# Graph messages: gathered rows copied and multiplied per group of four slots, not per octet of eight

## The diff under test

ScalarE's copy and GpSimd's product are issued once per group of four slots (half the columns each). TensorE signals the end of each group's gather, not of the octet's, and the counts that are waited for are adapted. VectorE still works by octet: it waits for the product of the octet's last group, and now also names the gather's semaphore.

```diff
             def multiply(m):
-                u, of = m % 2, len(octet(m)) * GROUP
-                pool.wait_ge(S["got_copied"], m + 1)
+                u = m % 2
                 wait(pool, S["added"], m - 1)
-                nc.gpsimd.tensor_tensor(prod[:, u, 0:of, :], got[:, u, 0:of, 0:EMB], got[:, u, 0:of, EMB:2 * EMB], ALU.mult).then_inc(S["prod_made"], 1)
+                for i, n in enumerate(octet(m)):
+                    mine = slice(GROUP * i, GROUP * i + GROUP)
+                    pool.wait_ge(S["got_copied"], n + 1)
+                    nc.gpsimd.tensor_tensor(prod[:, u, mine, :], got[:, u, mine, 0:EMB], got[:, u, mine, EMB:2 * EMB], ALU.mult).then_inc(S["prod_made"], 1)
...
             def copy_got(m):
-                u, of = m % 2, len(octet(m)) * GROUP
-                act.wait_ge(S["got_done"], m + 1)
-                wait(act, S["prod_made"], m - 1)
-                nc.scalar.activation(by_group(got[:, u, 0:of, :]), got_ps(m)[:, :, :, AW:GW], ACT.Copy).then_inc(S["got_copied"], 1)
+                u = m % 2
+                wait(act, S["prod_made"], 2 * (m - 1))
+                for i, n in enumerate(octet(m)):
+                    act.wait_ge(S["got_done"], n + 1)
+                    nc.scalar.activation(got[:, u, GROUP * i:GROUP * i + GROUP, :], got_ps(m)[:, i, :, AW:GW], ACT.Copy).then_inc(S["got_copied"], 1)
...
-                last.then_inc(S["got_done"], 1)
+                    last.then_inc(S["got_done"], 1)
...
-                dve.wait_ge(S["prod_made"], m + 1)
+                dve.wait_ge(S["prod_made"], octet(m)[-1] + 1)
+                dve.wait_ge(S["got_done"], octet(m)[-1] + 1)
                 V.tensor_reduce(adcw_ps(m)[:, 0, 0:of], prod[:, v, 0:of, :], AX.X, ALU.add).then_inc(S["added"], 1)
```

## The computation

```python
gate = silu(edge_attr @ W1.T + b1) @ W2.T + b2
ei = emb[atom_z[src]]
ej = emb[atom_z[dst]]
adapt_logit = sum(ei * (ej @ adaptW.T), axis=-1, keepdims=True)
gate = gate + adapt_logit
msg = gate * h[dst] * (cw * mj)[:, None]
agg = segment_sum(msg, src, num_segments=N)
```

## Baseline

| | |
|---|---|
| median of 3 runs | 1814.83 us (1812.93 to 1816.22) |
| the profiled execution, its span | 1812.0 us, 1810.3 us |
| first and last product of the message stage (L675), 163 of them | start at 1353.9 and 1762.2 us |
| busy between 1400 and 1790 us | PE 321.0, DVE 341.6, ACT 232.7, POOL 237.2 of 390 us |
| granted TensorE clock there, DMA share | 0.97, 0.75 |
| mean of one, VectorE L1442, L1444, L1446, L1449, L1458 | 426, 174, 554, 571, 558 ns |
| mean of one, POOL L675, L681 (whole octet) | 729, 904 ns |
| mean of one, ACT L793, L800, L806 (whole octet) | 597, 504, 539 ns |
| gathers in the trace begin at | 1600.61, 1603.05, 1605.62, 1608.06 us |

### Profiler output for the unedited kernel

How to read it: one execution, slowest core, us unless ns; L and a number is a source line. 1 busy time by engine, 2 the same in 40 slices (tenths; PEclk the granted TensorE clock), 3 DMA queues, 4 the chain that set the end, 5 groups by cost and what they waited for, 6 DMA issues and landing times. The chain is left out here.

```text
span 1810.3 us, 63984 instructions
## 1 busy us (share of the span) xinstructions
PE 1380.6 (76%) x21084; PEld 1154.3 (64%) x21084; DVE 1498.4 (83%) x6467; ACT 1127.5 (62%) x2282; POOL 1141.6 (63%) x1191
## 2 busy tenths in 40 slices
PE   4886878788787777887887877477738888888880
PEld 4654656666566666665666666477737887887870
DVE  9787999999999999999999999321158888888895
ACT  0232888787778877777878787463006666666660
POOL 7277777777777777777777777700006666666660
PEclk9999898888989888889888888699979999999995
DMA  6598455555655555555555555894746888888851
GB/s 243 192 323 280 145 167 175 170 168 158 176 165 166 171 175 160 163 176 168 163 161 176 165 168 172 304 308 156 266 122 201 245 239 247 244 242 244 243 170 13
DMA packets 276000, 352.47 MB, mean 195 GB/s; under 512 B 46072, under 2 KB 242826, under 8 KB 275844
## 3 DMA queue, kind: packets, MB, share of 16 engines
q1 hardware_dynamic: 241524, 294.33, 53.8%
q10 hardware_dynamic: 7200, 33.95, 5.0%
q0 software_dynamic: 27120, 22.03, 4.1%
HBM read 208.79 MB, written 141.34 MB: 193 GB/s over the span
## 5 line engine op out<-in xcount | busy, mean ns | idle before, releaser
L660 POOL DMA_INDIRECT records<-rec_r,pos_r x810 | 813.2, 1004 | 289.8 <-issue 229.9
L742 ACT ACTIVATE edges_or_nodes<-banks 128x1024 fp8e4<-128x1024 bf16 x325 | 315.0, 1023 | 12.8 <-PE banks L926 12.4
L918 PE MATMUL banks<-keys_or_work 128*128 128x128 bf16 x1300 | 181.1, 297 | 185.9 <-DVE keys_or_work L1295 164.6
L1007 PE MATMUL banks<-arena 125*128 125x81 bf16 x3900 | 260.2, 200 | 76.6 <-DVE banks L1449 45.7
L918 PEld LDWEIGHTS banks<-keys_or_work 128*128 128x128 bf16 x1300 | 135.2, 120 | 283.9 <-DVE keys_or_work L1295 256.7
L1295 DVE TENSOR_TENSOR keys_or_work<-iota_g,kcur 128x1024 bf16<-128x1024 bf16 x325 | 213.2, 697 | 79.5 <-ACT edges_or_nodes L734 28.2
L1217 DVE SCALAR_TENSOR_TENSOR same<-brow_r,room_r,earlier 128x128 bf16<-128x128 f16 x810 | 275.0, 339 | 0.0
L1007 PEld LDWEIGHTS banks<-arena 125*128 125x128 fp8e4 x3900 | 203.9, 96 | 105.8 <-DVE banks L1449 74.7
L675 POOL TENSOR_TENSOR room_or_got<-room_or_got 128x256 f32<-128x256 f32 (+1 forms) x163 | 118.5, 727 | 240.4 <-ACT room_or_got L793 240.4
L1010 PE MATMUL banks<-arena 125*128 125x32 bf16 x3900 | 251.1, 178 | 0.0
L766 ACT ACTIVATE rec_r<-banks,rec_r 128x48 f32<-128x48 f32 x810 | 172.5, 305 | 120.6 <-PE banks L899 120.0
(11 more groups left out here) (202 smaller groups left out, 2742.3 us busy)
## 6 DMA issues: line engine op xcount, KB each, us to landing
arena<-ones_dram SPq DMA_DIRECT2D x325, 192.0 KB, 2.9
ones_dram<-edges_or_nodes SPq DMA_DIRECT2D x162, 384.0 KB
records<-blank ACTq DMA_DIRECT2D x50, 663.0 KB, 7.3
arena<-records SPq DMA_DIRECT2D x325, 102.0 KB, 3.1
arena<-adj_dram SPq DMA_DIRECT2D x39, 832.0 KB, 7.2
brow_r<-bucket_dram SPq DMA_DIRECT2D x162, 160.0 KB
edges_or_nodes<-records SPq DMA_DIRECT2D x54, 465.0 KB
adj_dram<-keys_or_work SPq DMA_DIRECT2D x162, 128.0 KB
```

Source lines behind the costliest of these rows:

```text
L660: pool.indirect_dma_start(reach, bass.IndirectOffsetOnAxis(ap=pos_r[:, r, c:c + 1], axis=0), rec_r[:, r, c, :], None).then_inc(stored[r], 16)
L742: nc.scalar.activation(wide_s[:, k, p, GROUP * LANES:], turned_ps(p), ACT.Copy, saturate=False).then_inc(S["turn_copied"], 1)
L918: last = nc.tensor.matmul(counts_ps[:, PAIR_G * p + t // 2, :], hot[:, 2 * k + p, 1, :, t // 2 + t % 2 * 2], hot[:, 2 * k + p, 0, :, t // ...
L1007: nc.tensor.matmul(got_ps(m)[:, i, t, 0:TW], hot_t[0:L, u, 1, t, :], t3[:, p, j * TW:(j + 1) * TW], start=(p == 0), stop=(p == 2), skip_gr ...
```

## Expected

The prediction took a ring of latencies over two octets, about 5.0 us, to bound the message stage. Saving 0.10 to 0.15 us per octet over some 155 octets, 16 to 24 us, gave 1797 us, between 1786 and 1812 us.

## Timing with the edit

Faster: a run takes 1.2% less time than it did.

The changed kernel takes 1791.81 us (median of 4 runs, 1787.85 to 1795.30) against 1813.95 us before (median of 4 runs): a ratio of 0.9876, 95% interval 0.9849 to 0.9902.

The account below looks back on a forecast made before the run.

Parts of the forecast that it names:

- a ring of latencies over two octets: Message stage: no engine is full; gather, copy, product, sum, weight, gate, message and the next gather set about 5.0 us.
- the forecast for the stage: Message stage: a saving of 0.10 to 0.15 us per octet over some 155 steady octets, 16 to 24 us.
- The copy's part: ScalarE's copy: only its second half follows the gather, 0.38 us in place of 0.60, 0.22 us off.
- The step that the first product can begin before the gather ends: GpSimd: runs in order, so the last part occupies it until 1605.01; two half products of 0.46 us each follow.
- The step that the ring moves to the middle part, the last part and the two half products: Message stage: these replace gather and copy, putting GpSimd's added 0.2 us per octet on the path.
- The overlapped end: GpSimd's half products overlap neighbours: the second ends at 1605.82 instead of 1606.13, saving 0.31 us per two octets.
- The way to end slower: GpSimd: half products of about 0.6 us, 0.08 us before each; 0.12 us later per octet, about 1834 us; slower: chance 0.15.
- VectorE's five operations: VectorE, message stage: 2.28 us per octet in sum, a floor not reached; it would give some 38 us.

## Afterwards

### Why the prediction was right

- The main cause of the gain: before, the message stage ran on a ring of latencies over two octets of 5.01 us, gather, copy, product, sum, weight, gate, message, in which every step began as the one before it ended. The changed kernel shortens that ring at the copy (0.60 to 0.38 us behind the gather) and at the product (0.73 to 0.46 us behind the copy), to about 4.52 us by these differences, an estimate. A second ring is then the longer one and sets 4.72 us per two octets: message, high part, middle part, last part, the two half products, sum, weight, gate. First to last product went from 408.3 to 386.6 us, 21.7 us; the forecast for the stage was 16 to 24 us. On average an octet gains about 0.13 us (21.7 / 163).
- The copy's part, put at 0.22 us per two octets, was right. With the copy alone in halves (0.384 us for the second half in place of 0.597) two octets took 4.80 us, 0.21 us less, and the kernel 1799.95 us. This is about two thirds of the gain: 14.0 of 22.1 us.
- The step that the first product can begin before the gather ends, but that GpSimd is in the last part until then, was right, and it decides the sign. With the product alone in halves, behind a whole copy, the kernel was slower, 1830.12 us: two half products take 0.87 us where one takes 0.73, and they began 0.07 us later behind the copy than the whole one. Behind a halved copy, the same split gains 8.1 us more (1799.95 to 1791.81): the first half fills the 0.18 us in which GpSimd waited for the second copy. There the whole product ended 0.91 us after the last part (0.18 + 0.73), the second half ends 0.83 us after it (0.88 - 0.05); the 0.08 us between them is the step from 4.80 to 4.72 us per two octets.
- The step that the ring moves to the middle part, the last part and the two half products was right: with GpSimd's last part made for half of each octet only, 0.54 us in place of 0.90, the kernel before stayed at 1814.80 us, and the changed one fell from 1791.81 to 1784.40 us.
- The predicted time, 1797 us, was 5 us too high, well inside its range. The ring was forecast between 4.70 us (half products overlapped) and 4.81 us (not overlapped). The overlapped end holds: 4.72 us. The forecast time sat nearer the other end.
- The way to end slower, half products stretched to 0.6 us beside VectorE with a gap before each, did not come about: they took 461 ns on average and had no gap behind the last part.
- One number was slightly too high: VectorE's five operations were added up to 2.28 us per octet and called a floor. In the changed kernel VectorE went from one message to the next in 2.21 us (1600.33 to 1602.54) without a wait, as the remainder (L1462) begins before the message operation ends. Nothing in the sum hung on it; it was the bound of a gain that the second ring cut off earlier. But it is close: the octet behind that one took 2.50 us, with one wait of 0.21 us for the products, so in about one octet of two VectorE has no slack left.

The page "Perfetto Trace Analysis" of the Trainium skill, section "Optimizing Scalar/DVE Operations", says that where ScalarE or VectorE are not saturated but cause bubbles on other engines, breaking up instructions may let work complete sooner. The trace agrees for ScalarE's copy: GpSimd's wait for it fell from 0.40 to 0.18 us with that split alone.

The page "GPSIMD Engine Reference" of the Trainium skill, section "3.1 Elementwise — side-by-side cycle accounting", puts an elementwise GpSimd operation of two operands at about 2.6 cycles per element and core, and section "1. Specifications" the clock at 1.2 GHz. By these figures a column takes 2.17 ns, an estimate. The trace agrees nearly: 729 ns for 256 columns and 461 ns for 128 differ by 2.09 ns per column.

With 2.09 ns per column an operation of either size has about 0.19 us beside its columns. A split adds that once more, less the 0.05 us by which neighbours overlap: the 0.14 us between two half products (0.87 us) and a whole one (0.73 us). Where the first half filled a wait of 0.18 us the split paid, where there was no wait to fill it cost.

### What to carry to other kernels

Where no engine is full, write down the ring through the double buffer with start times from the timeline, and then the second-longest ring: a change pays the difference between the two, not what it takes off the first. Here the first ring fell by about 0.49 us per two octets (an estimate from the durations), and the kernel gained 0.29. Splitting a step paid here only where the first half could start before the whole one could: the producer's split (ScalarE's copy) paid alone, the consumer's (GpSimd's product) alone cost time, and the two together gave more than the first. So look at the producer first.

### What the runs showed of the hardware

- Back to back, GpSimd operations overlap by about 0.05 us: two products of 461 ns took 0.87 us together, and the first began 0.05 us before the last part ended. After a wait it was the other way: 0.07 us from ScalarE's end to GpSimd's start before the change, and 0.14 us with the product alone in halves. The chain of that kernel puts 0.02 us of it down to GpSimd's queue; what makes up the rest was not tried.
- The transfers come near to being a limit: in the changed kernel, at 4.72 us per two octets (257 GB/s, DMA share 0.87 between 1400 and 1700 us) no wait of TensorE for a transfer was listed (five of its waits, 1.6 us in total, are listed behind its own scatter, and what they waited for is not shown); with GpSimd's last part made for half of each octet as well, at 4.65 us (258 GB/s, 0.87), there were 14 in the same stretch, 8.6 us in total, and the transfer of the records held 16.7% of the chain.
- The message stage began at 1352.5 to 1358.4 us in the six traces (before, the change, the copy or the product alone in halves, and the short last part in either kernel), although nothing ahead of it was changed. The three kernels whose copy was in halves began it latest (1355.5 to 1358.4 us); whether that is chance was not tried. The changes of the medians and of the time from first to last product agree within 1.2 us in every kernel, so the start accounts for little of the gain.
